# Five PSUM banks between two consumers: three for ScalarE's chunk and two for VectorE's, where it was two and three

### What does this kernel compute?

```python
prev = x                                            # (b, 39, 16)
for k in range(3):
    h = prev.shape[1]                               # 39, then 128
    z = jnp.einsum('bmd,bhd->bdmh', x, prev).reshape(b, D, m * h)
    t = jnp.einsum('bdc,co->bdo', z, ws[k]) + bs[k]   # 128 outputs
    t = jnp.transpose(t, (0, 2, 1))
    t = t / jnp.sqrt(jnp.sum(t * t, axis=(-2, -1), keepdims=True))
    logit.append(t)
    prev = t
return jnp.sum(jnp.concatenate(logit, axis=1), axis=-1)
```

### Which lines change?

The five banks are dealt out the other way: `ODD_SLOTS` (ScalarE's) from 2 to 3, `EVEN_SLOTS` (VectorE's) from 3 to 2. Since 40 groups a tile are no multiple of three, ScalarE's bank number is now counted over all tiles.

```diff
-ODD_SLOTS = 2
-EVEN_SLOTS = 3
+ODD_SLOTS = 3
+EVEN_SLOTS = 2
 EVEN_SLOT = [n % EVEN_SLOTS for n in range(4 * GROUPS)]
...
-assert GROUPS % ODD_SLOTS == 0 and PAIRS * GROUPS % PRODUCT_SLOTS == 0
+assert PAIRS * GROUPS % PRODUCT_SLOTS == 0
...
+        def odd_slot(i, n):
+
+            return (i * PAIRS * GROUPS + n) % ODD_SLOTS
+
...
-                    ins = nc.scalar.activation(products[:, n % PRODUCT_SLOTS, cols], inner[POOL][n % ODD_SLOTS][:, cols],
+                    ins = nc.scalar.activation(products[:, n % PRODUCT_SLOTS, cols], inner[POOL][odd_slot(i, n)][:, cols],
...
-                    slot = (EVEN_SLOT[n], n % ODD_SLOTS)[e]
+                    slot = (EVEN_SLOT[n], odd_slot(i, n))[e]
```

### What does the profiler show before the change?

The page is one execution under the profiler, slowest core; times in us unless marked ns, Lnnn a source line. Parts: engine busy times, 40 slices in busy tenths (PEclk is TensorE's granted clock), DMA queues, the critical chain, the costliest instruction groups (busy, mean ns, idle before and its releaser), DMA issues. The chain is left out here.

```text
span 2002.4 us, 33992 instructions
## 1 busy us (share of the span) xinstructions
PE 1962.2 (98%) x8516; PEld 1556.3 (78%) x8516; DVE 1723.0 (86%) x5941; ACT 1542.4 (77%) x5293; POOL 1634.2 (82%) x999
## 2 busy tenths in 40 slices
PE   4999999999999999999999999999999999999997
PEld 3777787777887777877778877778877788777786
DVE  4988898888988888988889888889888898888897
ACT  3877787777887777877778877778777788777786
POOL 3888888888878888888888888888888888888887
PEclk9999999999999999999999999999999999999998
DMA  8210111110111101111101111011111011110000
GB/s 217 56 42 16 29 42 42 40 38 6 42 42 40 41 19 26 42 42 40 38 7 42 42 40 41 21 24 42 42 41 39 5 42 42 41 41 5 4 5 2
DMA packets 56975, 73.62 MB, mean 37 GB/s; under 512 B 16953, under 2 KB 26794, under 8 KB 56778
## 3 DMA queue, kind: packets, MB, share of 16 engines
q1 hardware_dynamic: 54603, 70.60, 15.2%
q10 hardware_dynamic: 2175, 0.85, 0.2%
HBM read 69.86 MB, written 1.57 MB: 36 GB/s over the span
## 5 line engine op out<-in xcount | busy, mean ns | idle before, releaser
L443 ACT ACTIVATE products<-inner,xrow 128x128 f32<-128x128 f32 x4992 | 1421.5, 371 | 401.5 <-PE inner L765 396.8
L635 DVE SCALAR_TENSOR_TENSOR part<-inner,xrow,part 128x128 f32<-128x128 f32 x4608 | 1302.5, 345 | 179.0 <-PE inner L765 168.5
L763 PE MATMUL inner<-wh,ph 128*128 128x512 f32 (+1 forms) x2560 | 1090.4, 426 | 3.9 <-ACT ph L428 3.9
L353 POOL TENSOR_TENSOR wide<-wide,products 128x1024 f32<-128x1024 f32 (+1 forms) x384 | 886.2, 2308 | 196.4 <-ACT products L443 186.7
L764 PE MATMUL inner<-wl,ph 128*128 128x512 f32 (+1 forms) x2560 | 987.8, 386 | 0.0
L765 PE MATMUL inner<-wh,pl 128*128 128x512 f32 (+1 forms) x2560 | 987.8, 386 | 0.0
L763 PEld LDWEIGHTS inner<-wh,ph 128*128 128x128 f32 x2560 | 481.5, 188 | 144.8 <-DVE part L635 36.9
L764 PEld LDWEIGHTS inner<-wl,ph 128*128 128x128 f32 x2560 | 482.2, 188 | 133.5 <-issue 52.2
L765 PEld LDWEIGHTS inner<-wh,pl 128*128 128x128 f32 x2560 | 480.9, 188 | 93.2
L353 POOL TENSOR_TENSOR wide<-products 128x1024 f32<-128x1024 f32 x128 | 306.4, 2394 | 105.4 <-ACT products L443 105.2
L708 PE MATMUL acc<-x,w0s 117*128 117x512 f32 (+1 forms) x448 | 230.5, 597 | 21.4 <-DVE x L322 21.4
(11 more groups left out here) (38 smaller groups left out, 536.5 us busy)
## 6 DMA issues: line engine op xcount, KB each, us to landing
x<-x SPq DMA_DIRECT2D x62, 546.0 KB
x<-x SPq DMA_DIRECT2D x31, 468.0 KB
xa<-x SPq DMA_DIRECT2D x31, 234.0 KB
xrow<-xr SPq DMA_DIRECT2D x64, 78.0 KB, 2.0
ws<-w SPq DMA_DIRECT2D x8, 512.0 KB, 11.8
out<-outb SPq DMA_DIRECT2D x96, 16.0 KB, 1.4
x<-x SPq DMA_DIRECT2D x3, 312.0 KB
ws<-w SPq DMA_DIRECT2D x2, 448.0 KB, 15.2
```

What stands on the lines that cost most here:

```text
L353: nc.gpsimd.tensor_tensor(wide[:, 0:n], before, product_pair(v, q)[:, 0:n], ALU.add).then_inc(adds, 1)
L443: ins = nc.scalar.activation(products[:, n % PRODUCT_SLOTS, cols], inner[POOL][n % ODD_SLOTS][:, cols], ACT.Copy, scale=xrow[layer - 1][:, ...
L635: ins = nc.vector.scalar_tensor_tensor(to, source, scalar, sum_, ALU.mult, ALU.add)
L763: nc.tensor.matmul(to, ph[k][:, rows], high, start=True, stop=False)
```

### What were the times without the change?

| | us |
|---|---|
| median of 3 runs (2002.56 to 2004.72) | 2003.93 |
| the profiled execution's own time | 2004.24 |
| its span | 2002.4 |
| TensorE busy (PE) | 1962.2 (98%) |
| VectorE busy (DVE) | 1723.0 (86%) |
| GpSimd busy (POOL) | 1634.2 (82%) |
| ScalarE busy (ACT) | 1542.4 (77%) |

### Did it help?

New time over old: 1.0484, so slower.

The changed kernel takes 2100.64 us, the median of four runs (2099.85 to 2101.11), against 2003.56 us before: 1.0484 times as long, with a 95% interval of 1.0466 to 1.0502. The profiled execution spans 2098.0 us; the mean granted clock of TensorE is 0.996 of full speed, as before. So 96 us of span (2098.0 - 2002.4 = 95.6) were added, and they have to be found.

The account below looks back on a forecast made before the run. TensorE was taken to bound the kernel; delays of 1.6 + 1.5 = 3.1 us a tile, times 31 of the 32 tiles, give 96 us on 2003.9: 2100 us, with a range of 2070 to 2128.

Parts of the forecast that it names:

- TensorE is busy throughout, and an added wait of it lengthens the end: First quarter of a tile: TensorE is busy for all 15.70 us at full clock, so any added wait lengthens the end.
- The cluster of the first quarter costs about 1.6 us: End of first quarter: with two banks group 10 needs group 8, done near 970.6: 1.5 us later, about 1.6 with signal.
- The cluster at the start of the last quarter costs about 1.5 us: Start of last quarter: group 2 is done near 1009.7, group 4 starts at 1008.26 before the change: again about 1.5 us.
- Each of these was worked out as one wait of one group: Both clusters: group 10 waits for group 8 and group 4 for group 2, 1.6 and 1.5 us a tile, both lost.
- The other quarters have slack: Quarters without a charged delay: slack, above all in the second, where layer 0's products fill TensorE.
- The strongest case for "not slower": VectorE's lag absorbed, uncharged weight-load waits of 52.2 + 21.8 us gone as ScalarE's banks: 1930 us; faster 0.02, within 0.2% 0.03.

### Why was the prediction right?

The main cause: TensorE bounds this kernel, and with two banks it must wait for VectorE where VectorE falls behind in a cluster of extra operations; that costs 3.08 us a tile (the four quarters of a tile take 64.19 us against 61.11), which over 31 of the 32 tiles is the 96 us. (A quarter has ten groups, and for each group TensorE fills one bank for VectorE.) Taking VectorE's third bank away alone, with ScalarE left at two, gave 2099.23 us against 2100.64 for the whole change. Moving seven extra operations of VectorE and one of ScalarE out of the clusters, with the banks as changed, brought it to 2030.72 us, while the same moves with three banks gave 2000.6 against about 2004.

- *TensorE is busy throughout, and an added wait of it lengthens the end.* Held: 1.64 us a tile were added in the second quarter, 1.37 in the last, 0.06 in the third, and the sum over the run, 96.6 us, is the difference of the spans (2098.0 - 2002.4 = 95.6) within 1 us. TensorE's wait for VectorE's multiply-adds, as its weight loads show it, rose from 36.9 to 158.3 us.
- *The cluster of the first quarter costs about 1.6 us.* It costs 1.64, and TensorE's last delayed load comes 1.63 us late against VectorE's work. The loss appears one quarter later than it is made: VectorE works on without a gap through the cluster, and idles once it is out of it, since TensorE is late.
- *The cluster at the start of the last quarter costs about 1.5 us.* 1.37 there and 0.06 just before it, 1.43 together; the delayed load comes 1.53 us late, so about 0.1 us of it was won back.
- *Each of these was worked out as one wait of one group,* the one right behind the first quarter (group 10, counted from 0) and group 4 of the last, from when VectorE had finished the group two before. The form was off, the size not: TensorE waits ahead of nearly every group of the cluster, six times from group 4 to group 10, and the delay adds up (the 8.45 us from group 4 to group 10 became 9.92, and group 4 was late already). It came out right because VectorE never runs dry inside these clusters: its own pace, read from the trace before, doesn't change (a first quarter takes it 15.40 us against 15.39), so the last group's delay already holds those ahead of it.
- *The other quarters have slack.* Held for the third to 0.06 us. In the second quarter TensorE's work for layer 0 gives VectorE so much time that three more operations moved there from the first quarter did no harm: with two banks the kernel became 40 us faster by it.
- *The strongest case for "not slower"* was that 74 us of idle weight loads without a releaser were ScalarE's banks in disguise. They weren't. The larger row of these, 52.2 us in 217 times, is the same to 0.1 us with two banks for ScalarE and with three, and the kernel with two and two takes 2099.23 us, as that with three for ScalarE does (2100.64). The smaller row, 21.8 us, grew to 40.0, and to 39.9 with two banks for each. ScalarE itself got only more idle: ahead of its multiplications 491.9 us in place of 401.5.

One size was wrong on the way, in what was expected when three of the first cluster's operations were moved away: a remaining lag of under 1 us was to cost nothing with two banks. A single extra operation of 0.6 us already makes TensorE's weight load wait 0.2 us, so the move won 40 us, not 53. The four products for layer 0 that stayed there still cost: the first quarter took 14.02 us with two banks and 13.63 with three, and 0.39 us over 32 tiles is about the missing 13.

### What carries over to other kernels?

In this kernel the number of banks that a consumer needed was set by its worst lag behind the producer, not by its mean load: VectorE had 0.6 us to spare in a quarter of 15.7 us and lost 96 us without its third bank, ScalarE had 2.4 and gained nothing by a third. Where extra operations come in clusters, compare when the consumer finishes group n - k with when the producer wants to start group n, for the k banks that it would have; the largest such delay of a cluster was its price here, within 0.1 us, as the consumer ran dry afterwards. And a bank can partly be paid for by order: spreading operations into a stretch where the producer has other work won 70 of the 97 us back.

### What did the runs show beyond that?

In these runs the busy share of matmuls hardly fell when they waited. In a first quarter of the changed kernel, below, TensorE's matmuls count as busy for 15.03 of 15.50 us, although its groups start 1.63 us late by the end; the weight loads' busy time, 10.99 us, fell from the 12.55 of such a stretch of 15.70 us in the kernel before, and tells it (us, then busy time and instructions of PE, PEld, DVE, ACT and POOL, clock, DMA share, GB/s):

```profile
1000.50:1016.00 15.50, 15.03 (x64) 10.99 (x63) 14.90 (x47) 12.69 (x44) 13.97 (x10) 1.00 0.02 6
```

The windows differ by 0.2 us, and the later one holds six weight loads fewer (63 against 69), one group of both chunks, so the difference of 1.56 us is no exact measure of the waits.
